# Aggregation products placed between the first layer's products in a graph network's message loop

## The diff under test

`aggregate` is taken apart into `sum_of`, the two products of one tile and one part, and `sums_ready`, its two waits. `hidden1(n, u + 1, sums)` now issues the products of group `sums` = u - 1 between its own: four behind each seed, two behind each transpose. Their order among themselves and their number stay. The old `aggregate` is still used where no first layer follows.

```diff
+            def sum_of(n, u, t, c):
+                bank = psG[u % 2]
+                for k in range(2):
+                    last = pe.matmul(bank[:, k, :], h2[c][:, u % 2, t, k * P:(k + 1) * P], hot_e[:, u % GUN, t, :],
+                                     start=(t == 0 and c == 0 and k == 0), stop=True, skip_group_check=True)
+                if t == GT - 1 and c == 2:
+                    last.then_inc(agg_summed, 1)
+
+            def sums_ready(n, u):
+                pe.wait_ge(part3_ready, (n + u) * 2 + 2)
+                pe.wait_ge(agg_added, n + u + 1)
+
-            def hidden1(n, u):
+            def hidden1(n, u, sums):
...
                 for k in range(2):
                     bank = ps1[u % 2][k]
                     pe.matmul(bank[:, :], bw[0:GWM, s, k * P:(k + 1) * P], hot_t[0:GWM, s, :], start=True, stop=True, skip_group_check=True)
+                    if sums is not None and k == 0:
+                        sums_ready(n, sums)
+                    if sums is not None:
+                        for c in range(2):
+                            sum_of(n, sums, 2 * k, c)
                     for t in range(GT):
                         if k == 0:
                             pe.wait_ge(gathered[s][t], (n if u < GUN else n + GUN) * 4 + 16)
                         last = pe.matmul(bank[:, t * P:(t + 1) * P], ga[:, s, t, k * P:(k + 1) * P], T.ident[:, :],
                                          is_transpose=True, start=False, stop=True, skip_group_check=True)
+                        if sums is not None:
+                            tile, part = ((2 * k, 2), (2 * k + 1, 0), (2 * k + 1, 1), (2 * k + 1, 2))[t]
+                            sum_of(n, sums, tile, part)
                     last.then_inc(h1_summed, 1)
...
             def body(n, i, first, last):
                 for u in range(GUN):
                     hidden2(n, u)
+                    sums = None if first and u == 0 else u - 1
                     if not (last and u == GUN - 1):
-                        hidden1(n, u + 1)
-                    if not (first and u == 0):
-                        aggregate(n, u - 1)
+                        hidden1(n, u + 1, sums)
+                    else:
+                        aggregate(n, sums)
```

More of the change, by code:

```diff
@@ L1281, in aggregate @@
             def aggregate(n, u):
-                pe.wait_ge(part3_ready, (n + u) * 2 + 2)
-                pe.wait_ge(agg_added, n + u + 1)
-                bank = psG[u % 2]
+                sums_ready(n, u)
                 for t in range(GT):
                     for c in range(3):
[L1288 to L1291, removed]
+                        sum_of(n, u, t, c)
             def body(n, i, first, last):
@@ L1305, in end @@
                 pe.wait_ge(tables_next, p + 1)
-            sweeps(pe, lambda n: hidden1(n, 0), body, end)
+            sweeps(pe, lambda n: hidden1(n, 0, None), body, end)
             pe.wait_ge(later_in, 96)
```

## The computation

```python
msg_in = jnp.concatenate([node_features[row], node_features[col]], axis=-1)
h = jax.nn.relu(msg_in @ Wm1 + bm1)          # 256 wide
h = jax.nn.relu(h @ Wm2 + bm2)               # 256 wide
messages = h @ Wm3 + bm3
agg = jax.ops.segment_sum(messages, col, num_segments=num_nodes)
count = jax.ops.segment_sum(jnp.ones((messages.shape[0],), messages.dtype), col, num_segments=num_nodes)
agg = agg / jnp.clip(count, 1.0)[:, None]
```

## Where the time went without the edit

| what | value |
|---|---|
| median of three runs | 1877.44 us (1876.4 to 1879.72) |
| profiled execution: time, span | 1872.72 us, 1871.0 us |
| granted TensorE clock, mean of the span | 0.957 |
| TensorE busy from 1000 to 1200 us, and clock | 200.00 us of 200, 1.00 |
| VectorE, ScalarE, GpSimd busy in the same stretch | 182.04, 158.22, 152.16 us |
| one aggregation product, mean of its record, 1000 to 1700 us | 180 ns |
| one transpose, mean of its record, same stretch | 272 ns |

### Its profile

One profiled execution on the slowest core, in us unless ns is written; L12 is line 12 of the kernel. 1 busy time (PEld: TensorE's weight loads), 2 busy tenths in 40 slices (PEclk: granted clock), 3 DMA queues, 4 the chain that ended last, 5 costly groups with the idle time before them and its releaser, 6 DMA issues.

```text
span 1871.0 us, 53738 instructions
## 1 busy us (share of the span) xinstructions
PE 1635.9 (87%) x15240; PEld 1416.6 (76%) x15240; DVE 1578.4 (84%) x3399; ACT 1270.7 (68%) x2277; POOL 1151.0 (62%) x1202
## 2 busy tenths in 40 slices
PE   5767888888787767499999999999999999999986
PEld 3445677776666655289999999999999999999964
DVE  5778999887777778579999999999999999999976
ACT  5023567777787773467777777777777777777751
POOL 4212456666677642277777777777777777777720
PEclk9899999998988888799999999999999999999989
DMA  4023467788887871555555555555555555555511
GB/s 101 23 47 77 103 132 144 146 151 152 156 152 155 146 147 59 152 145 139 141 139 142 141 141 140 141 139 142 141 142 141 140 139 141 141 142 141 139 44 35
DMA packets 141999, 237.50 MB, mean 127 GB/s; under 512 B 27997, under 2 KB 92849, under 8 KB 141914
## 3 DMA queue, kind: packets, MB, share of 16 engines
q0 software_dynamic: 49632, 143.79, 31.9%
q1 hardware_dynamic: 92282, 92.73, 21.3%
HBM read 186.67 MB, written 10.68 MB: 105 GB/s over the span
## 4 chain that ended last, share of the span: by engine, by line
PE 56%; DVE 1%; DMA 0%; issue 0%; ACT 0%; POOL 0%; SPq 0%; ACTq 0%; DVEq 0%; POOLq 0%
PE ps L1271 11%; PE ps L1272 10%; PE ps L1277 10%; PE ps L1251 9%; PE psA L1289 6%; PE ps L1246 5%; PE ps L1256 2%; PE ps L990 1%; PE ps L1001 1%; PE ps L998 1%; PE psA L1009 0%; DMA bias_f<-in_L_gnn_bm 0%; DVE x L1062 0%; ACT u L1023 0%; DMA ga<-table_a,idx 0%
## 5 line engine op out<-in xcount | busy, mean ns | idle before, releaser
L1222 POOL DMA_INDIRECT ga<-table_a,idx x784 | 762.0, 972 | 247.9 <-issue 70.7
L618 POOL DMA_INDIRECT head_n<-scr_eye,row_at x250 | 293.6, 1174 | 290.3 <-PE psC L667 185.9
L1271 PE MATMUL ps<-wm_hi,h_hi 128*128 128x256 f32 x1568 | 404.4, 292 | 0.7 <-ACT h_hi L1323 0.7
L1272 PE MATMUL ps<-wm_lo,h_hi 128*128 128x256 f32 x1568 | 383.0, 278 | 0.0
L1327 ACT ACTIVATE h<-ps 128x512 bf16<-128x512 f32 x392 | 234.0, 597 | 179.4 <-PE ps L1277 179.4
L1271 PEld LDWEIGHTS ps<-wm_hi,h_hi 128*128 128x128 f32 x1568 | 294.6, 188 | 31.9 <-ACT h_hi L1323 27.1
L1425 DVE TENSOR_TENSOR h<-rest,h 128x512 bf16<-128x512 f32 x392 | 269.0, 686 | 52.9 <-ACT h L1331 52.9
L1420 DVE SCALAR_TENSOR_TENSOR rest<-ps,h 128x512 f32<-128x512 f32 x392 | 268.0, 686 | 35.3 <-ACT h L1327 21.5
L1272 PEld LDWEIGHTS ps<-wm_lo,h_hi 128*128 128x128 f32 x1568 | 295.0, 188 | 0.0
L676 PE MATMUL psC<-ring_n,ring_m 128*126 x1180 | 232.5, 328 | 55.5 <-DVE ring_n L862 32.0
L1414 DVE SCALAR_TENSOR_TENSOR h_lo<-ps,h_hi 128x512 fp32r<-128x512 f32 x392 | 264.1, 691 | 10.0 <-ACT h_hi L1323 5.1
(11 more groups left out here) (191 smaller groups left out, 2582.5 us busy)
## 6 DMA issues: line engine op xcount, KB each, us to landing
dstb<-scr_dst SPq DMA_DIRECT2D x196, 126.0 KB
cnt<-stage SPq DMA_DIRECT2D x125, 195.3 KB
cnt<-stage SPq DMA_DIRECT2D x125, 109.9 KB
ga<-table_a,idx POOLq DMA_INDIRECT x784
bw<-table_b SPq DMA_DIRECT2D x196, 63.0 KB
table_b<-cnt SPq DMA_DIRECT2D x12, 336.0 KB
head_n<-scr_eye,row_at POOLq DMA_INDIRECT x250, 6.4
table_a<-pr SPq DMA_DIRECT2D x12, 224.0 KB
```

What stands on the lines that cost most here:

```text
L618: pool.indirect_dma_start(head_n[:, w % HEADS, s, :], None, scr_eye, bass.IndirectOffsetOnAxis(ap=row_at[:, w % ROWS_AT, s:s + 1], axis=0) ...
L1222: pool.indirect_dma_start(ga[:, u, k, :], None, table_a, bass.IndirectOffsetOnAxis(ap=idx[:, u, k:k + 1], axis=0)).then_inc(gathered[u][k] ...
L1271: pe.matmul(ps2[q][:, t % 2, :], hi, w_hi[:, k, :], start=False, stop=True, skip_group_check=True)
L1272: pe.matmul(ps2[q][:, t % 2, :], hi, w_lo[:, k, :], start=False, stop=True, skip_group_check=True)
```

## Measured

Run time went up by 9.2%.

The kernel after took 2050.11 us (median of 8 runs, 2047.32 to 2055.38), the kernel before, on the same chips, 1876.76 us. The ratio is 1.0923 with a 95% interval of 1.0906 to 1.0941: 173 us slower.

What follows compares the result with a forecast made beforehand. The prediction took the message loop to be bound by ScalarE's gapless chain as well as TensorE. 105 us for the products' place, about 108 us in all with weight loads, gave 1985 us, range 1935 to 2050.

Steps and rivals of the forecast that it cites:

- TensorE's gapless rows do not make it the only bound: Message loop, between two second layers: ScalarE also works without a gap, and the products fill time TensorE would otherwise wait.
- the place costs 0.54 us a turn: 22 of 24 products ahead of the first layer's last transpose delay ScalarE's high part: 0.54 us a group, 105 us.
- the earlier wait for VectorE's third bf16 part costs nothing: Message loop: VectorE was through part 3 by 1203.19, so waiting for it earlier costs nothing.
- exposed and hidden weight loads about cancel: First layer's transposes: exposed loads add up to some tens of ns each, or hidden product loads give some 0.55 us back.
- the load behind a short product is the reason: First layer's transposes: a four-byte load of 0.11 us may be exposed behind a short product, some tens of ns a transpose.

## Looking back

### Why the prediction was right, and which term was too small

The main cause: before, the 24 small aggregation products stood behind the first layer's last transpose, where TensorE would only have waited for ScalarE's high part of the first layer. Left out there, all but two, they gave no time back (1873.3 us against 1879.9 us, ratio 0.999 with an interval of 0.9964 to 1.0016). Moved ahead of the transposes, in one run and with nothing mixed, they cost 115 us (1988.8 against 1873.9), which is their plain time: 24 x 25 ns x 194 turns. The kernel after pays that for 22 of them, 107 us. Most of the other 66 us, some 55, come because its eight transposes that directly follow a small product each take longer (0.145 us to the next product, against 0.108 us behind another transpose): their 4-byte weight load is no longer covered by a long product ahead of them.

Point by point:

- *That TensorE's gapless rows do not make it the only bound.* Right. TensorE was busy for 200.00 of 200 us, yet the second layer's first weight load stood idle until ScalarE's high part had ended, and began 0.05 us after it. With 22 of the 24 products left out TensorE stood 0.42 us there in each turn and the time did not move. The Trainium skill's page Perfetto Trace Analysis, section Identifying the Most-Contended Engine, says that the busy share of matmuls is no good measure of how close TensorE is to its limit. This trace agrees, with 200.00 busy us of 200 beside half a microsecond a turn that was to spare.
- *That the place costs 0.54 us a turn, 105 us.* Right, and confirmed by itself: 0.60 us a turn for 24 products ahead of the last transpose is 25 ns each, so 0.55 us for 22. There was no slack in ScalarE's chain to soften it.
- *That the earlier wait for VectorE's third bf16 part costs nothing.* Right for the kernel after: VectorE was through it 0.7 us before the first seed, and TensorE shows no gap at the first products. The same waits placed together with the first layer's, ahead of the seed, did cost some 0.15 us a turn in one variant (2022.6 us with 12 products ahead of each seed, a turn of 5.86 us, against 1988.8 us and 5.71 us with all 24 ahead of the first layer's waits).
- *That exposed and hidden weight loads about cancel, 3 us in all.* This is the term that was too small, and most of the miss (2050.1 measured, 1985 forecast, just past the upper end of the range). The turn grew by 0.89 us; less the 0.55 us of the place, 0.34 us is left, 66 us in 194 turns. Eight transposes in a turn directly follow a small product. From such a transpose to the next product it is 0.145 us in the mean from 1000 to 1700 us. Before, the eight took 0.109 us each in the mean, those behind a seed included: 0.035 us more each, 0.28 us a turn, 55 us. Nothing was given back. The other 0.06 us have no cause tried here: 0.03 us is that the small products ahead of the last transpose take 26.5 ns each (28 ns the first behind a transpose), and 0.03 us is in the second layer, whose products start 117.7 ns apart against 116.4. Two variants bear the size out: with two such transposes and 24 products ahead of the last transpose a turn grew by 0.70 us (0.61 for the products, 0.07 for the transposes, 0.02 in the second layer), with four and 12 by 0.48 us (0.32, 0.14 and 0.03).
- *That the load behind a short product is the reason.* Right, as far as the distances between starts show it. A transpose's slot, from its start to that of the next product, was 0.145 us behind a product of 42 columns, and 0.108 us behind one of 168 columns, as it is behind another transpose. With all eight of these products widened fourfold the kernel took 2062.4 us, 12 us more than the 2050.1 us of the kernel after and not the 70 us that the added columns alone would come to.

Why one load is long and the other short: 4-byte weights went in 0.11 us apart (1206.15 to 1206.26 in the kernel before), bf16 weights of the same 128 columns every 25 ns. The Trainium skill's page TensorE: Matmul & The Clock Gate gives the time of a plain load in ns as the columns divided by 1.2 in its section LDWEIGHTS (loading the stationary operand), which makes an estimate of 107 ns for 128 columns; the 0.11 us of this trace agree. By its section Weight-path perf modes — Fast Weight Load (FWL) and DoubleRow a faster load is on for 128 weights of a type other than FP32, measured at about twice the speed; here the bf16 loads came over four times as fast as the 4-byte ones, so this trace agrees that they are faster, and its own figure decides by how much. The 25 ns also mean that the products had no load time worth hiding under a transpose: they were the cheap side, and the transposes lost their own cover.

### What to carry to other kernels

Before moving work between other work of the same engine, ask which product's end releases another engine, and keep everything that it does not need behind it. A row of busy time without a gap can be filler: look at what ends last ahead of the next stage, and leave the filler out once to see whether the time moves. Mixing short products between ones with a long weight load hid nothing here, as the short ones load fast; it took away the long product or the equal neighbour under which the long load was hidden.

### What was not expected of the hardware

- Small products ahead of a seed, behind five waits, were preceded by idle weight loading in nearly every turn, 0.2 us in the mean. The waits for weight loads of that kernel, with 12 products ahead of each seed, summed from 1100 to 1700 us:

```profile
PEld ps L1290 <- ACT h_hi L1338: 88.3, 103, 0.9
PEld psA L1241 <- issue: 19.0, 97, 0.3
```

  The columns are total us, times and longest. In 97 of some 102 turns TensorE waited, and the profile names no releaser. With all 24 products ahead of the first layer's waits the gap was gone. The load started 0.21 us behind the end of VectorE's one-hots in the middle turn (0.209 at the least), where in the kernel after, with three waits ahead of the seed, it started 0.126 us behind them (0.124 at the least). So the one-hots seem to release it in both, and some 0.09 us come on top with the two further waits. Why these cost that was not tried apart.
- The price of an uncovered transpose was 0.04 us, though its load lasts 0.11 us and the product ahead of it takes 25 ns. In the timeline a transpose starts 0.02 us after its load has begun and before that load's record ends (1205.96, load from 1205.94 for 0.14 us), so part of the load may run beside the transpose itself. How the rest is covered stays open.
